# A graph attention layer: TensorE's block loop written out, and ScalarE's normalization steps moved by a quarter

## The diff under test

TensorE's program for blocks 1 to 7 is made by a Python loop, so that every block is written out and the engine has no loop. The constants put the exponential, the residual with the moments, the shifts, the normalization and the store one quarter later; the division stays where it was, after quarter 3. ScalarE's exponential was one quarter behind the division and is two behind it now, and its normalization stays two behind the shifts.

```diff
-    AT_DIVIDE, AT_EXP, AT_FINISH, AT_SHIFTS, AT_NORM, AT_STORE = 3, 4, 4, 5, 7, 7
+    AT_DIVIDE, AT_EXP, AT_FINISH, AT_SHIFTS, AT_NORM, AT_STORE = 3, 5, 5, 6, 8, 8
...
             pe.wait_ge(wh_copied, NB)
             for h in range(1, H):
                 unit(0, h)
-            with pe.Fori(1, NB - 1) as c:
+            for c in range(1, NB):
                 for h in range(H):
                     unit(c, h)
-            for h in range(H):
-                unit(NB - 1, h)
```

## The program it belongs to

```python
def gnn(H, A, W, a_l, a_r):
    mask = A + jnp.eye(n, dtype=A.dtype) > 0
    Wh = (H @ W).reshape(n, N_HEADS, D_K)
    sl = jnp.einsum('nhd,hd->nh', Wh, a_l)
    sr = jnp.einsum('nhd,hd->nh', Wh, a_r)
    e = leaky_relu(sl[:, :, None] + sr.T[None, :, :], negative_slope=0.2)
    e = jnp.where(mask[:, None, :], e, -jnp.inf)
    alpha = jnp.nan_to_num(softmax(e, axis=2), nan=0.0)
    out = jnp.einsum('nhm,mhd->nhd', alpha, Wh).reshape(n, OUT_DIM)
    return elu(out)
x = layernorm(x + gnn(x, adj, W, a_l, a_r))
```

## Where the time went without the edit

| | |
|---|---|
| median of 3 runs | 644.4 us (643.84 to 644.95) |
| the profiled execution, time | 644.19 us |
| its span | 642.4 us |
| mean granted clock of TensorE | 0.946 |
| PE busy (matmuls) | 546.4 us, 85% of the span |
| DVE (VectorE) busy | 568.3 us, 88% |
| ACT (ScalarE) busy | 545.0 us, 85% |
| POOL (GpSimd) busy | 54.4 us, 8% |
| matmuls of the quarters, L387 | x8192, 489.1 us |
| ScalarE's comparisons in quarters, L506 | x674, 428.1 us |
| VectorE's comparisons, L663 | x286, 123.4 us |
| VectorE's joining with the mask, L677 | x128, 161.3 us |
| VectorE's second set of bits, L683 | x128, 91.0 us |

### Profiler output for the unedited kernel

How to read it: one execution, slowest core, us unless ns; L and a number is a source line. 1 busy time by engine, 2 the same in 40 slices (tenths; PEclk the granted TensorE clock), 3 DMA queues, 4 the chain that set the end, 5 groups by cost and what they waited for, 6 DMA issues and landing times.

```text
span 642.4 us, 21024 instructions
## 1 busy us (share of the span) xinstructions
PE 546.4 (85%) x8455; PEld 522.8 (81%) x8455; DVE 568.3 (88%) x916; ACT 545.0 (85%) x951; POOL 54.4 (8%) x38
## 2 busy tenths in 40 slices
PE   4995755989979978997899789979998989997991
PEld 2464655989979978997899789879998989997991
DVE  3567999898898999899989999899989998989983
ACT  1578398987899979999799979997999799989952
POOL 2017572000000000000000000000000000001000
PEclk9999697999979989998999899989999889998996
DMA  7765577897769877877977687678976989512000
GB/s 247 245 183 148 164 190 207 213 181 116 182 182 194 206 174 164 206 189 168 218 202 190 166 197 187 177 165 201 213 196 177 177 194 193 103 31 66 4 2 33
DMA packets 122391, 106.81 MB, mean 166 GB/s; under 512 B 72632, under 2 KB 85432, under 8 KB 122300
## 3 DMA queue, kind: packets, MB, share of 16 engines
q1 hardware_dynamic: 118080, 101.28, 67.3%
q10 hardware_dynamic: 4224, 4.19, 2.0%
HBM read 84.41 MB, written 4.26 MB: 138 GB/s over the span
## 4 chain that ended last, share of the span: by engine, by line
issue 84%; PE 5%; ACT 4%; DVE 3%; DMA 2%; POOL 1%; SPq 0%; POOLq 0%; ACTq 0%; DVEq 0%
ACT sgn L492 2%; PE acc L424 2%; DVE store_parts L826 1%; DMA bits<-in_x 1%; PE acc L387 1%; DMA mask<-adj_by 1%; ACT store_parts L562 1%; PE tb L402 1%; POOL store_parts L354 1%; PE acc L445 1%; PE acc L402 0%; POOL scratch L354 0%; DVE bits L677 0%; DVE mask L653 0%; ACT y L536 0%
## 5 line engine op out<-in xcount | busy, mean ns | idle before, releaser
L387 PE MATMUL acc<-store_parts,bits 128*128 128x130 f16 x8192 | 489.1, 224 | 72.1 <-DVE bits L677 51.2
L387 PEld LDWEIGHTS acc<-store_parts,bits 128*128 128x128 fp8e4 x8192 | 483.8, 100 | 78.0 <-issue 78.0
L506 ACT ACTIVATE sgn<-slb,slr 128x512 int8<-128x512 f32 x674 | 428.1, 721 | 4.7 <-ACT y L536 4.7
L677 DVE SCALAR_TENSOR_TENSOR bits<-sgn,mask 128x1024 uint32<-128x1024 uint32 x128 | 161.3, 1260 | 28.2 <-ACT sgn L506 21.5
L663 DVE TENSOR_SCALAR sgn<-slb,nsr 128x512 uint8<-128x512 f32 x286 | 123.4, 480 | 0.0
L683 DVE TENSOR_SCALAR bits<-bits 128x1024 uint32<-128x1024 uint32 x128 | 91.0, 711 | 0.3
L640 DVE TENSOR_SCALAR adj_by<-adj_in 128x2048 uint8<-128x2048 int32 x64 | 78.3, 1223 | 0.0
L521 ACT ACTIVATE scratch<-acc,cn 128x130 f32<-128x130 f32 x128 | 46.1, 363 | 9.7 <-PE acc L387 9.7
L345 POOL TENSOR_TENSOR rstd<-var,half 128x4 f32<-128x4 f32 x8 | 9.7, 1211 | 526.3 <-DVE var L740 526.3
L492 ACT ACTIVATE sgn<-slb,slr 128x512 int8<-128x512 f32 x64 | 40.4, 711 | 0.0
L530 ACT ACTIVATE y<-y 128x1024 f32<-128x1024 f32 (+2 forms) x9 | 8.7, 962 | 33.5 <-DVE y L713 33.5
(11 more groups left out here) (72 smaller groups left out, 185.3 us busy)
## 6 DMA issues: line engine op xcount, KB each, us to landing
adj_in<-in_adj SPq DMA_DIRECT2D x128, 512.0 KB, 4.9
slb<-sl_rows SPq DMA_DIRECT2D x32, 256.0 KB, 4.6
bits<-in_x SPq DMA_DIRECT2D x8, 512.0 KB, 8.9
xin<-in_x SPq DMA_DIRECT2D x8, 512.0 KB, 5.2
out<-y ACTq DMA_DIRECT2D x8, 512.0 KB, 4.1
mask<-adj_by SPq DMA_TRANSPOSE x128, 4.8
wts<-in_L_gnn_W SPq DMA_DIRECT2D x1, 256.0 KB, 2.8
y<-in_L_gnn_a_l SPq DMA_DIRECT2D x1, 128.0 KB, 4.0
```

What stands on the lines that cost most here:

```text
L387: last = nc.tensor.matmul(acc[:, bank, col:col + PW], by[i][:, q, b, s, :], parts[:, QB * k + q, b, h, i, :], start=first, stop=final, ski ...
L506: last = nc.scalar.activation(to[:, q, b, :], slb[:, h, :], ACT.Sign, bias=slr[:, QB * k + q, b, H + h:H + h + 1])
L677: nc.vector.scalar_tensor_tensor(out=pairs[k][1], in0=sgn[:, k, :], scalar=FLIP, in1=m, op0=ALU.bitwise_xor, op1=ALU.bitwise_and).then_inc ...
```

## Expected

VectorE and ScalarE together were taken to bound the steady blocks. Removing 13.3 us of VectorE's waits and about 1.5 us in the last block gave 644.4 - 14.8 = 629.6 us; with some wait staying, 631 us, between 625 and 640.

## Timing with the edit

Faster: a run takes 1.1% less time than it did.

The changed kernel took 636.85 us (median, 636.27 to 638.62) against 644.66 us for the kernel before in the same comparison: a ratio of 0.9885, interval 0.9862 to 0.9909. That is 7.8 us less, where 13 us less was forecast. The time lies in the stated range of 625 to 640 us. The gain of 1.15% is clear of the noise, but it is under 2%: by a bar of 2% the kernel is the same as before, for which 0.04 was forecast, and it is faster, for which 0.90 was forecast, only if any gain clear of the noise counts.

What follows compares the result with a forecast made beforehand.

Steps and rivals of the forecast that it cites:

- What set the pace: Steady blocks: VectorE and ScalarE set the pace together, TensorE follows; ScalarE's exponential wait returns as 2.2 us a block on VectorE.
- TensorE's loop: TensorE's loop turn: some 5.8 us a block, absorbed today, perhaps not at a faster pace; writing it out alone gains nothing.
- VectorE's waits for ScalarE, 13.3 us over six blocks, go: Steady blocks: with the exponential a quarter later, VectorE's 13.3 us of waits for ScalarE vanish; its other short waits stay.
- fall in bunches: ScalarE's exponential and normalization still come bunched, so some wait stays: likeliest time 631 us instead of 629.6 us.
- The last block: Last block, which has the same exponential: may give about 1.5 us more.
- The way to a slower time: VectorE's residual meets a just-begun exponential: 1 us wait in each of seven blocks, nothing regained, 651 us; slower 0.06.

## Review

### Why the prediction was right in direction and too fast by 6 us

- **What set the pace: right.** The prediction took VectorE and ScalarE as the pair that sets the pace, with ScalarE's wait at the exponential (23.0 us in about six blocks) returning as a wait of VectorE for comparisons (13.3 us). Moving the steps alone, with TensorE's loop kept, gave 637.58 us against 644.78 us, the same as the full change (636.85 us). So the new step constants bring the gain, and the main cause is the later exponential: ScalarE no longer meets a division that isn't done. Its wait there fell from 23.0 to 1.3 us, and VectorE's wait for comparisons from 2.13 to 1.08 us a block, about what the period of a block lost (0.89 us). That it is the exponential among the steps that moved together is read from these waits; no run moved it alone.
- **TensorE's loop: right.** The prediction said that the turn is absorbed, and that writing the blocks out gains nothing by itself. Written out alone the kernel took 644.69 us, a ratio of 1.0005 (0.9994 to 1.0016). TensorE's idle 3.2 to 4.1 us at the turn became longer waits for VectorE. The prediction also left open that the turn might come onto the path at a faster pace. It did not, down to 65.6 us a block: 630.36 us written out, 630.88 us with the loop. The Trainium skill says in "Runtime: NRT & Kernel Launch", section "Instruction fetch mechanics", that a taken branch to code outside the fetched pages stalls the engine, and that this is one reason why kernels prefer to be unrolled. An idle time of 3.2 to 4.1 us at each turn agrees with a stall there, though no run here shows that the fetch is its cause. Unrolling gained nothing here, since TensorE was ahead of its inputs: it still waited 20.8 us for VectorE in the same blocks.
- **The step that failed: "VectorE's waits for ScalarE, 13.3 us over six blocks, go".** They fell to 7.0 us only. The period of a block went from 67.61 to 66.72 us, 0.9 us less where 2.2 us were counted. The prediction treated the exponential as the only place at which ScalarE meets VectorE. The next one is the normalization, which needs VectorE's shift. The change moved both by one quarter, so the normalization stayed two quarters behind the shifts, while ScalarE now came 3.7 us earlier (3.94 us of wait at the exponential in the kernel before, 0.24 us in the changed one). It then waited 2.67 us for the shift, and VectorE waited 1.08 us for ScalarE's comparisons some 11 us later. With the normalization and its store moved by one more quarter and nothing else, the wait for the shift was gone, the period was 65.61 us and the time 630.36 us, near the 629.6 us that the prediction gave if the whole wait went. So this wait was 6.5 of the 7.3 us between 629.6 us and the measured 636.85 us.
- **It could be read beforehand.** These are VectorE's shift, ScalarE's normalization and its next exponential in the kernel before, then that exponential in the changed one:

```profile
387.01 0.16 DVE L744 SCALAR_TENSOR_TENSOR shift<-mv,rstd 128x4 f32<-128x4 f32 x1
...
388.55 2.08 ACT L536 ACTIVATE y<-y,shift,rstd 128x256 f32<-128x256 f32 x4
...
443.76 1.06 ACT L530 ACTIVATE y<-y 128x1024 f32<-128x1024 f32 x1 [3.94 <-DVE y L713]
```

```profile
440.23 1.06 ACT L528 ACTIVATE y<-y 128x1024 f32<-128x1024 f32 x1 [0.24 <-DVE y L711]
```

VectorE's shift ended at 387.17 us (start 387.01, 0.16 long) and ScalarE's normalization began at 388.55 us without a wait: a margin of 1.4 us. Taking 3.9 us of wait out ahead of it leaves a wait of about 2.5 us there, by this estimate; 2.67 us was measured. The prediction said that some of the wait would stay because ScalarE's exponential and normalization fall in bunches, and priced that at 1.4 us. The price was 6.5 us, and the reason was the wait for the shift; that the time still fell into the range is owed to the width of the range.
- **The last block: about right, for a mixed reason.** 1.5 us were expected from it. From the start of VectorE's addition of the own edges in block 7 to the end, the profiled executions took 76.3 us before and 73.6 us after, 2.7 us less. The kernel with the new step constants alone took 75.2 us there, 1.1 us less, with the same low clock of TensorE in this part as the kernel before (a mean of 0.83 over the 10 us in which TensorE's last run begins, in both). The other 1.6 us go with that clock, told below, and not with the written-out blocks: with TensorE's loop kept and the normalization after quarter 9 the part took 73.6 us too.
- **The way to a slower time did not come about.** It was a wait of VectorE, at the residual, for an exponential that has just begun (651 us). In the steady blocks of the changed kernel VectorE shows no wait at its residual.

### What to carry to other kernels

When two engines pass work to each other at several places, a wait taken out at one place makes that engine early at the next: before counting the whole wait as gain, read the margin at each later meeting point, and subtract. Two steps that are moved together keep their distance, and the distance may be what is too small now. Idle time at a loop's turn is worth nothing while the engine still waits for its inputs in the same loop; look at what that idle time turns into.

### What was not expected of the hardware

**The same matmuls at the end took 36.43 us or 38.06 us, and the end of the kernel came later by as much.** These are TensorE's last run of 640 matmuls in the changed kernel, and in the kernel with the new step constants alone, each after the same wait of 2.73 us:

```profile
583.63 36.43 PE L387 MATMUL acc<-store_parts,bits 128*128 128x130 f16 x640 [2.73 <-DVE bits L675]
```

```profile
583.82 38.06 PE L387 MATMUL acc<-store_parts,bits 128*128 128x130 f16 x640 [2.73 <-DVE bits L677]
```

The stretch from 580 to 590 us of the two, in the same order (length, then busy time of PE, its weight loads, DVE, ACT and POOL, then the granted clock):

```profile
580.00:590.00 10.00, 7.26 (x129) 7.12 (x127) 9.71 (x25) 8.26 (x15) 2.05 (x1) 1.00 0.34 103
```

```profile
580.00:590.00 10.00, 7.26 (x101) 7.12 (x98) 9.71 (x25) 8.27 (x16) 2.05 (x1) 0.83 0.31 101
```

One had the full clock (2.4 GHz) behind the wait, the other a mean of 0.83, which is the full clock and its half (1.2 GHz) mixed: 101 matmuls against 129 in the stretch. The Trainium skill gives these two levels in "TensorE: Matmul & The Clock Gate", section "What's actually happening". The traces agree: from 585 to 587 us the clock is 0.50 in the slower of the two and 1.00 in the other. In the last block TensorE does hold up ScalarE (for 2.75 us before its last four scalings, in both), and the parts from VectorE's addition of the own edges in block 7 to the end (73.6 and 75.2 us) differ by the same 1.6 us. The low clock doesn't come from the loop: with the loop kept and the normalization after quarter 9, the run of 640 took 36.43 us again. What decides between the two is open. In the steady blocks of the changed kernel no engine shows a wait for TensorE, so a lowered clock costs nothing there.

**Taking out the five stalls at TensorE's turns did not raise its clock.** The mean granted clock was 0.946 in the profiled execution of both kernels. With the blocks written out and nothing else changed it was 0.940 to 0.947 over ten executions, against 0.943 to 0.949 over thirteen of the kernel before. The turn at 296.6 us of the kernel before was followed by 3.5 us at a clock of 0.52; in the changed kernel the 3.65 us of wait for VectorE at 319.1 us was followed by 3.5 us at 0.63. The idle time had moved, and so had the slow stretch behind it.
